# Feed-forward weights turned before the launch; low-rank terms, sums and halves made inside the first chunk

## What was changed

The feed-forward weights arrive turned, one array per hidden tile, the last tile padded with zeros to 128; the low-rank matrices arrive laid out three times at rows 0, 32 and 64. So TensorE turns no weights. For each third of a tile (gate, up, down; numbered d = 3j + i) TensorE makes only the low-rank term in a bank (`delta`), VectorE adds it to the raw weights in place (`weight_full`), ScalarE rounds the sum to the high half (`weight_hi`) and GpSimd makes the low half (`weight_lo`). Five of the 33 are made ahead of the first product; the other 28 stand between the gate, up and down products of the first chunk. Bank 3 serves the low-rank terms from d = 4 on, and gate and up products share banks 0 to 2 in all chunks. The input's first half is loaded first, in four pieces, ahead of the weights; its second half behind three weight tiles.

```diff
+            for t in range(CT):
+                sp.dma_start(xres[:, t, :], x_tiles[:, t, :]).then_inc(s_x[t], 16)
+            for j in range(3):
+                load_ffn(j)
+            sp.dma_start(xres[:, CT:TT, :], x_tiles[:, CT:TT, :]).then_inc(s_x[CT], 16)
+            for j in range(3, HT):
+                load_ffn(j)
...
+        def gu_bank(c, j, i):
+            return (2 * (c * HT + j) + i) % 3
+        def delta_bank(d):
+            return bank[{1: 0, 2: 1, 3: 2}.get(d, 3)]
+        def deltas_after(j):
+            return [[d for d in (3 * j + 5 + i,) if d < 3 * HT] for i in range(3)]
...
# TensorE
-                    for i, b in enumerate((g, u)):
-                        for k in range(KD):
-                            pe.matmul(b[:, k * P:k * P + p], raw_gu[0:p, j % RAW, i, k * P:(k + 1) * P], ident[0:p, 0:p],
-                                      start=(k == 0), stop=False, is_transpose=True, skip_group_check=True)
...
+            def delta(d):
+                j, i = d // 3, d % 3
+                if i == 0:
+                    pe.wait_ge(s_ltlo, 2 * (j + 1))
+                if d == 0:
+                    pe.wait_ge(s_lplo, 2)
+                if d >= 4:
+                    pe.wait_ge(s_full, 1 if d == 4 else d)
+                b = delta_bank(d)
+                if i < 2:
                     for k in range(KD):
+                        mm = pe.matmul(b[:, k * P:(k + 1) * P], LP[:, i * D + k * P:i * D + (k + 1) * P],
+                                       LT[:, j % 2, i * P:(i + 1) * P], start=(k == 0), stop=True, skip_group_check=True)
+                else:
+                    mm = pe.matmul(b[:], LT[:, j % 2, 2 * P:3 * P], LP[:, 2 * D:3 * D], start=True, stop=True)
+                mm.then_inc(s_delta, 1)
+            def first_chunk():
+                pe.wait_ge(s_ident, 2)
+                for d in range(4):
+                    delta(d)
+                for t in range(CT):
+                    turn_x(0, 0, t)
+                delta(4)
+                pe.wait_ge(s_xlo[0], CT)
+                for j in range(HT):
+                    first, second, third = deltas_after(j)
+                    gate_or_up(0, 0, j, 0)
+                    for d in first:
+                        delta(d)
+                    gate_or_up(0, 0, j, 1)
+                    for d in second:
+                        delta(d)
+                    if j == HT - 1:
+                        turn_next(0, 0, 0)
+                        turn_next(0, 0, 1)
+                    if j >= 1:
+                        down(0, 0, j - 1)
+                    for d in third:
+                        delta(d)
+                turn_next(0, 0, 2)
+                turn_next(0, 0, 3)
+                down(0, 0, HT - 1)
...
# ScalarE
+            def weight_hi(d):
+                j, i = d // 3, d % 3
+                act.wait_ge(s_full, d + 1)
+                nc.scalar.copy(W[slot(j)][:, 2 * i, :], WF[slot(j)][:, 2 * i + 1, :]).then_inc(s_whi, 1)
...
# VectorE
+            def weight_full(d):
+                j, i = d // 3, d % 3
+                dve.wait_ge(s_delta, d + 1)
+                w = WF[slot(j)][:, 2 * i + 1, :]
+                nc.vector.tensor_tensor(w, delta_bank(d)[:], w, ALU.add).then_inc(s_full, 1)
...
+                lora_whole_lo(ROWS_3[2], slice(0, 2 * D))
+                lora_lo(0)
+                half_stats(0, 0)
+                lora_whole_lo(ROWS_3[1], slice(2 * D, 3 * D))
+                lora_lo(1)
+                weight_full(0)
+                weight_full(1)
+                normalize_tiles(0)
+                weight_full(2)
+                weight_full(3)
+                inputs_lo(0, 0)
+                weight_full(4)
+                lora_lo(2)
                 for j in range(HT):
+                    first, second, third = deltas_after(j)
+                    for d in first:
+                        weight_full(d)
+                    if j + 3 < HT:
+                        lora_lo(j + 3)
+                    hidden(0, 0, j)
+                    for d in second + third:
+                        weight_full(d)
...
# GpSimd
+            def weight_lo(d):
+                j, i = d // 3, d % 3
+                pool.wait_ge(s_whi, d + 1)
+                nc.gpsimd.tensor_tensor(W[slot(j)][:, 2 * i + 1, :], WF[slot(j)][:, 2 * i + 1, :],
+                                        W[slot(j)][:, 2 * i, :].bitcast(F32), ALU.subtract).then_inc(s_wlo, 1)
```

More of the change, by code:

```diff
@@ L47 @@
 TURNED_N = (512, 512, 256)
-RAW = 4
 ROWS_3 = (0, 32, 64)
 LROWS = ROWS_3[2] + RANK
[L52 to L55, removed]
+LP_WIDTH, LT_WIDTH = 3 * D, 3 * P
 def fills(u):
@@ L98, in slot, with prog @@
     return HT - 1 - j
[L101 to L116, removed]
+def prog(nc, x_in, Wq_a, q_ln, pair_q, Wkv_a, kv_ln, pair_v, ffn_w, lora_p, lora_j, rope_tok, rope_t, mask_in,
+         w_scratch, out):
     with ExitStack() as ctx:
@@ L146, in prog @@
             HL = sb("HL", [P, 2, CH], F32R, ffn)
+            with ExitStack() as stage:
+                LPraw = sb("LPraw", [LROWS, LP_WIDTH], F32, stage)
+                LP = sb("LP", [LROWS, LP_WIDTH], F32R, stage)
+                LT = sb("LT", [LROWS, 2, LT_WIDTH], F32R, stage)
             gap = sb("gap", [P, 16 * 256], F32, ffn)
             XN = sb("XN", [P, CT, D], F32, ffn)
[L150 to L154, removed]
+            W, WF = [], []
+            for n in range(HT):
+                with ExitStack() as stage:
+                    WF.append(sb(f"WF{n}", [P, 6, 512], F32, stage))
+                W.append(sb(f"W{n}", [P, 6, 512], F32R, ffn))
         with ExitStack() as att:
@@ L186, in prog @@
             PT = sb("PT", [P, 3, 1280], F32, att)
[L188 to L191, removed]
+        s_x = [sem(f"s_x{t}") for t in range(CT + 1)]
+        s_lp_in = sem("s_lp_in")
         s_mask = sem("s_mask")
         s_ident = sem("s_ident")
[L194 to L202, removed]
+        s_raw = [sem(f"s_raw{j}") for j in range(HT)]
+        s_lphi = sem("s_lphi")
+        s_lplo = sem("s_lplo")
+        s_lthi = sem("s_lthi")
+        s_ltlo = sem("s_ltlo")
+        s_delta = sem("s_delta")
+        s_full = sem("s_full")
         s_whi = sem("s_whi")
@@ L272, in x_bank @@
             if n == 0 and c == 0:
[L274 to L278, removed]
+                return bank[4 + t]
+            if c == 0:
+                return bank[(2 + t) % 4]
+            return bank[(3, gu_bank(0, HT - 2, 1), gu_bank(0, HT - 1, 0), gu_bank(0, HT - 1, 1))[t]]
+        def gu_bank(c, j, i):
[4 more added lines that the diff above has]
+            return [[d for d in (3 * j + 5 + i,) if d < 3 * HT] for i in range(3)]
         ring = ring_uses()
@@ L300, in _, with load_ffn @@
         def _(sp):
-            sp.dma_start(mask[:], mask_in).then_inc(s_mask, 16)
[L302 to L315, removed]
+            x_tiles = x_in.rearrange("(t p) d -> p t d", p=P)
+            def load_ffn(j):
+                sp.dma_start(WF[slot(j)][:, 1::2, :], ffn_w[j].rearrange("p (i n) -> p i n", i=3)).then_inc(s_raw[j], 16)
+                sp.dma_start(WF[slot(j)][0:LROWS, 4, 0:LT_WIDTH], lora_j[j]).then_inc(s_raw[j], 16)
+            for t in range(CT):
[5 more added lines that the diff above has]
+                load_ffn(j)
+            sp.dma_start(mask[:], mask_in).then_inc(s_mask, 16)
             sp.dma_start(lnw[:, 0:1], q_ln[0:P]).then_inc(s_lnw, 16)
@@ L415, in second_half @@
                     normalized(n, CT + t, XN[:, t, :])
+            def weight_lo(d):
[4 more added lines that the diff above has]
+            def first_chunk():
+                ln_rstd(0, 0)
+                for d in range(5):
+                    weight_lo(d)
+                for j in range(HT):
+                    first, second, third = deltas_after(j)
+                    for d in first + second + third:
+                        weight_lo(d)
+                    if j == 3:
+                        ln_rstd(0, 1)
+                    if 4 <= j < 4 + CT:
+                        if j == 4:
+                            pool.wait_ge(s_xt[0], CT)
+                        normalized(0, CT + j - 4, XN[:, j - 4, :])
             def latents(rotary_weights):
@@ L504, in turn_x @@
                 mm.then_inc(s_xt[n], 1)
[L506 to L537, removed]
-                    for i, b in enumerate((g, u)):
-                        for k in range(KD):
-                            pe.matmul(b[:, k * P:k * P + p], raw_gu[0:p, j % RAW, i, k * P:(k + 1) * P], ident[0:p, 0:p],
-                                      start=(k == 0), stop=False, is_transpose=True, skip_group_check=True)
-                    for k in range(KD):
[L543 to L552, removed]
-                    pe.matmul(d[0:p, :], SA[:, a0:a0 + p], SBT[:, b0:b0 + D], start=False, stop=True,
-                              skip_group_check=True).then_inc(s_wt, 1)
@@ L556, in gate_up @@
-            def gate_up(n, c, j):
-                p = rows_of(j)
-                if n == 2:
```

(279 more changed lines are left out.)

80 lines of the change are left out of this document (4 added, 76 removed).

## The computation

```python
def _matmul_lora(x, w, a, b):                      # rank 16
    return x @ w.T + (x @ a.T) @ b.T
def ffn(x):                                        # 512 -> 1376 -> 512
    gate = _matmul_lora(x, gate_w, gate_a, gate_b)
    up = _matmul_lora(x, up_w, up_a, up_b)
    return _matmul_lora(silu(gate) * up, down_w, down_a, down_b)
x = x + 0.5 * ffn(layernorm(x))
x = x + attention(layernorm(x))                    # latent attention, 32 heads, causal
x = x + 0.5 * ffn(layernorm(x))
```

## The kernel as it stood

| | |
|---|---|
| median of 3 runs | 948.35 us (946.46 to 948.43) |
| profiled execution | 947.29 us, span 945.6 us, mean granted clock 0.986 |
| busy: TensorE, VectorE, ScalarE, GpSimd | 894.6, 530.1, 461.9, 241.7 us |
| share of TensorE in the chain that ended last | 85% |
| line 570 (gate and up products) in that chain | 26% |
| line 582 (down products) in that chain | 12% |

### Its profile

The page is one execution under the profiler, slowest core; times in us unless marked ns, Lnnn a source line. Parts: engine busy times, 40 slices in busy tenths (PEclk is TensorE's granted clock), DMA queues, the critical chain, the costliest instruction groups (busy, mean ns, idle before and its releaser), DMA issues.

```text
span 945.6 us, 13448 instructions
## 1 busy us (share of the span) xinstructions
PE 894.6 (95%) x4881; PEld 721.6 (76%) x4881; DVE 530.1 (56%) x1466; ACT 461.9 (49%) x1178; POOL 241.7 (26%) x297
## 2 busy tenths in 40 slices
PE   4889999999857899999999999999998999999997
PEld 4878888888846668778778787787786678888885
DVE  4942224223967777777777777777776632232222
ACT  3620011001668887887888788788877210010000
POOL 4040004000345433443433533434421040000000
PEclk9989999999989999999999999999999999999999
DMA  8996000000400111100111101110010491001001
GB/s 239 317 421 257 1 1 1 1 1 0 154 21 1 46 45 46 45 25 22 46 45 45 45 1 46 45 45 26 28 66 1 198 427 41 1 1 45 1 1 44
DMA packets 24402, 67.23 MB, mean 71 GB/s; under 512 B 6048, under 2 KB 12192, under 8 KB 21520
## 3 DMA queue, kind: packets, MB, share of 16 engines
q1 hardware_dynamic: 20896, 66.00, 18.8%
q10 hardware_dynamic: 3440, 0.36, 0.4%
HBM read 46.96 MB, written 19.40 MB: 70 GB/s over the span
## 4 chain that ended last, share of the span: by engine, by line
PE 85%; ACT 6%; DVE 5%; issue 1%; POOL 1%; DMA 1%; ACTq 0%; DVEq 0%; POOLq 0%
PE bank L570 26%; PE bank L582 12%; PE bank L721 11%; PE bank L771 9%; PE bank L754 7%; PE bank L739 7%; ACT PR L964 2%; PE bank L684 1%; ACT SB L951 1%; PE bank L699 1%; PE bank L700 1%; PE bank L701 1%; PE bank L702 1%; PE bank L703 1%; PE bank L540 1%
## 5 line engine op out<-in xcount | busy, mean ns | idle before, releaser
L570 PE MATMUL bank<-XT,W 128*128 128x512 f32 (+1 forms) x1056 | 249.1, 392 | 4.1 <-DVE XT L1048 4.1
L570 PEld LDWEIGHTS bank<-XT,W 128*128 128x128 f32 (+1 forms) x1056 | 197.4, 187 | 49.4 <-DVE XT L1048 4.9
L869 ACT ACTIVATE S<-bank 128x512 f32<-128x512 f32 (+1 forms) x44 | 26.3, 598 | 311.6 <-PE bank L570 311.6
L1113 DVE TENSOR_TENSOR H<-bank,S 128x512 f32<-128x512 f32 (+1 forms) x44 | 30.4, 691 | 251.7 <-PE bank L570 251.7
L964 ACT ACTIVATE PR<-PR,low 128x512 f32<-128x512 f32 (+3 forms) x256 | 142.3, 557 | 56.0 <-DVE low L1251 55.6
L721 PE MATMUL bank<-KT,QH 128*128 128x512 f32 (+3 forms) x512 | 133.9, 343 | 2.4 <-DVE low L1251 2.4
L473 POOL TENSOR_TENSOR QF<-QF,SB 64x512 f32<-64x512 f32 x64 | 81.7, 1277 | 205.5 <-DVE SB L1240 203.0
L1251 DVE CUSTOM_DVE_ANT_0 PR<-bank,mask 128x512 f32<-128x512 f32 (+3 forms) x256 | 115.2, 486 | 9.1 <-PE bank L721 6.2
L739 PE MATMUL bank<-ident,PR 128*128 128x128 f32 x640 | 102.6, 275 | 9.3 <-DVE PR L1262 6.9
L582 PE MATMUL bank<-W,HH 128*128 128x512 f32 (+1 forms) x352 | 108.9, 390 | 0.0
L972 ACT COPY PT<-bank 128x512 f32<-128x512 f32 (+1 forms) x192 | 92.8, 508 | 19.8 <-PE bank L739 19.1
(11 more groups left out here) (119 smaller groups left out, 1136.6 us busy)
## 6 DMA issues: line engine op xcount, KB each, us to landing
w_scratch<-W SPq DMA_DIRECT2D x11, 1536.0 KB, 18.3
W<-w_scratch SPq DMA_DIRECT2D x11, 1536.0 KB, 20.5
PV<-in_pair_v SPq DMA_DIRECT2D x16, 576.0 KB, 3.9
PQ<-in_pair_q SPq DMA_DIRECT2D x16, 448.0 KB, 4.6
raw_gu<-in_gate_w SPq DMA_DIRECT2D x10, 256.0 KB, 4.1
raw_gu<-in_up_w SPq DMA_DIRECT2D x10, 256.0 KB, 4.6
raw_d<-in_down_w SPq DMA_DIRECT2D x10, 256.0 KB, 5.6
xres<-in_x SPq DMA_DIRECT2D x1, 2048.0 KB, 11.3
```

The costliest lines, as they stand in the source:

```text
L570: mm = pe.matmul(b[0:p, :], W[:, slot(j), 2 * i + w, k * P:k * P + p], XT[:, x, k, :], start=(k == 0 and w == 0 and x == 0), stop=(k == KD ...
```

## On the chip

| | before | after |
|---|---|---|
| median | 948.39 us (946.46 to 950.64, 4 runs) | 939.32 us (938.51 to 939.49, 4 runs) |
| profiled execution, span | 947.29 us, 945.6 us | 938.51 us, 936.8 us |
| busy: TensorE, VectorE, GpSimd | 894.6, 530.1, 241.7 us | 883.5, 544.5, 276.4 us |
| first gate product starts | 52.53 us | 23.65 us |
| first chunk lasts | 94.49 us | 113.78 us |

The account below looks back on a forecast made before the run. TensorE was taken to set the pace where the change acts. From 948.35 us, 29.5 came off for the earlier start, 12 for low-rank terms and 1.5 for clock and handshakes came back: 932 us; forecast 931, range 923 to 940.

Parts of the forecast that it names:

- The direction: Whole kernel: faster, at a chance of 0.93; 0.03 within 0.2%, 0.04 slower.
- The start, put at 23 us: First gate product at 23 us, 29.5 us earlier; weights land near 13 us, normalising to first product takes 7.4 us.
- The low-rank terms on TensorE, put at 12 us: Between first-chunk products: 18 gate and up terms cost 7.6 us, ten down terms at 0.45 us cost 4.5 us.
- Clock and hand-offs, put at 1.5 us: Cold clock and handshakes give back about 1.5 us more of the earlier start.
- The way to the other side: First chunk: TensorE waits on the single low-rank bank, 2 us a tile, 22 us, gives 954 us; chance of slower 0.04.
- GpSimd should stay off the path: First chunk: three subtractions a tile, 3.9 us, and a 2.1 us normalisation in four tiles, against TensorE's 9.3 us a tile.
- Everything behind the first chunk "as long as before": The second chunk and everything behind it should last as long as before.

## Review

### Why the prediction held, and which of its terms were off

**The direction and the main cause.** The forecast was 931 us (its sum gave 932), range 923 to 940; 939.32 us was measured, near the upper end: a gain of 9.1 us, where 17.4 us had been forecast. The main cause of the gain is that the products no longer wait for all eleven tiles: they start after five thirds of weights at 23.65 us, not at 52.53 us, 28.9 us earlier, of which the longer first chunk gives back 19.3 us. The turned arrays alone don't bring it. With turned weights, but all low-rank terms, sums and high halves made ahead of the first product, the kernel took 968.0 us, and 952.7 us with GpSimd kept out of that stage: no faster than the 948 us of before. Both are one way of building such a stage; a better one wasn't tried.

**The start, put at 23 us.** The product started at 23.65 us. The loads were to land near 13 us, and the last rows needed landed at 13.6 us. The way from normalising to the first product was to take 7.4 us as before, and took 7.37 us, but by luck: before, 3.0 us of it were a wait of VectorE behind the turning of the last tile. That wait is gone, and in its place stand two sums (1.2 us) and a normalisation that lasts 1.8 us longer beside GpSimd's subtractions. The prediction named the two sums, but neither the wait that went nor the longer normalisation.

**The low-rank terms on TensorE, put at 12 us.** Right in the sum, not in its parts. In the run with one sum of VectorE moved (below), where TensorE alone sets the pace, a tile lasts 9.40 us against 8.16 us before: 1.03 us of terms and 0.2 us by which the products between them are longer, some 11.6 us over 28 terms. A gate or up term cost the 0.4 us expected, a down term 0.23 us in the chain and not 0.45 us; the longer products, which the prediction didn't have, made up for it. Cutting the terms to a quarter took 6.2 us off the time (4.7 us by the spans).

**Clock and hand-offs, put at 1.5 us: this term failed.** It was 19.3 - 11.6 = 7.7 us. Three parts make it up, by the trace of the change. TensorE waited 2.7 us in the first tile for the single bank of the low-rank terms, which VectorE emptied only behind the hidden tile's operations. The two slow stretches, the first twelve products at 4.57 us and the second tile's gate products at 5.23 us with their terms, cost about 4.7 us, 1.9 us more than the 2.8 us of slow clock that the kernel before had at its start. And the later tiles lost 3.1 us, up to 0.6 us each, to a chain through VectorE. With the sum of the third that is multiplied behind the up products put ahead of the hidden tile, and nothing else changed, the kernel took 931.3 us, 8.0 us less than the change. In its trace the wait fell to 1.0 us, the second tile's gate products took 2.80 us and not 5.23, and the chain was TensorE's again.

**The way to the other side.** I had named this very wait as what could turn the change into a loss, at 2 us a tile or 22 us in all, and kept it out of the sum. The mechanism was there, the size of the rival wasn't: from the second tile on, the down products (2.8 us) stand between the up products and the next term and cover most of it. Only the first tile has none. In the sum the wait still had a price: without it and what followed the time was 931.3 us.

**"GpSimd should stay off the path": wrong.** TensorE never waits for GpSimd's own results, its 1.29 us subtractions keep up. But they hold up VectorE. With the low halves of the weights made by VectorE and none by GpSimd, the low-rank halves took 367 ns each and not 761 ns, a tile in the steady part fell from 9.97 to 9.40 us, and the kernel took 937.2 us, although VectorE had 33 operations more; part of the gain was lost in the fourth tile, which took 12.1 us and not 10.0, as VectorE's low halves and four statistics (2.4 us) came onto the path. The clearest measure is the stage with all terms, sums and high halves made ahead: 968.0 us with GpSimd's subtractions beside it, 952.7 us with them after it, and 5.5 against 3.7 us a tile.

**Everything behind the first chunk "as long as before".** Right: the second chunk's first 48 products took 10.88 us, and the spans lost only 0.8 us of the 9.6 us.

### What to carry to other kernels

When preparation moves in between the products, what sets the price is the order of the queue of the engine that serves both. Put the operation that frees TensorE's next bank ahead of operations whose result is needed a tile later; moving one sum was worth 8.0 us here, nearly as much as the whole change. Look at the first tile by itself, since it lacks the work that covers waits in all others; here 2.7 us of waiting there was followed by some 2.9 us of slow products, and with a wait of 1.0 us these stayed away. Where VectorE combines two operands from SBUF, look at what GpSimd does beside it, and again when an order changes: with the sum moved, the subtraction for the hidden tile's low half (two operands in SBUF) came to stand beside one of GpSimd's and took 1.65 us (median) where it had taken 0.69 us. It was off the path there.

### What the runs showed of the hardware

**VectorE stands still beside GpSimd, for some operations.** The timeline of the kernel after:

```profile
22.79 3.92 POOL L389 TENSOR_TENSOR W<-WF,W 128x512 fp32r<-128x512 f32 x3 [3.52 <-ACT W L842]
...
24.22 2.65 DVE L1067 TENSOR_TENSOR LT<-WF,LT 16x256 fp32r<-16x256 f32 x2
```

Two small subtractions that take 0.41 and 0.28 us alone took 2.65 us and ended with GpSimd's third one, at 26.9 against 26.7 us. The four normalisations, which read one tensor and two columns of scalars from SBUF, took 3.81 us beside GpSimd's first subtractions, and 1.91 us in the kernel before and in the run without these subtractions. The sums that read one operand from PSUM took 0.69 us in all runs, with GpSimd busy or not. The Trainium skill, "SBUF — State Buffer", section "SBUF: two separate sides", says that VectorE and GpSimd share a pair of ports as an exclusive lock, held for a whole instruction, and that a VectorE operation with two SBUF inputs is locked out while a GpSimd operation that reads SBUF runs. By that rule, the traces agree for the two subtractions: 1.23 and 1.25 us in place of 0.41 and 0.29 us.

**The clock after a short wait.** In the traces, after waits of TensorE of 2.73 us (the change) and 2.25 us (low halves on VectorE) in the first tile the granted clock fell to 0.50; after one of 1.00 us (the sum moved) it stayed at 1.00, and the lengths of the products bear both out. These are three traces of one tile; what exactly makes the clock fall is not shown. The Trainium skill, "TensorE: Matmul & The Clock Gate", section "Part 1: The HAM clock gate", gives two levels, 1.2 and 2.4 GHz; the windows that aren't mixed show 0.50 and 1.00, in agreement.

**Slow products at a granted clock of 1.00.** The first twelve gate products took 4.57 us in the change and 4.72 us with the sum moved, against 2.80 us later, and the windows from 24 to 28 us show 1.00 in both. With the low halves on VectorE the same products took 4.21 us, and there these windows show 0.71 and 0.50. The stage made all ahead shows it more plainly. The down terms took the same time in both runs of it (first the run with GpSimd beside the stage, then the one with GpSimd after it):

```profile
L511 PE MATMUL bank<-LP,LT x5: 735/735/736, 27.9 to 49.9; 80*128 80x512 f32 x5
L512 PE MATMUL bank<-LP,LT x8: 735/735/735, 24.9 to 51.4; 80*128 80x512 f32 x8
```

But the granted clock is recorded as 1.00 for this stretch in the first and as 0.50 in the second, and where the products run fast such a term takes 0.40 us. So a recorded 1.00 ahead of a trace's first drop does not show a full clock here; the length of an operation does. Why the record differs is left open.
